# Feed-forward weight quantization interleaved with the first feed-forward token tile, and the output projection run at the end of its own query tile

## The diff under test

The steps that quantize w1 and w2 leave the preparation stage. Three pairs of them (one step of w1, one of w2) are emitted ahead of the first feed-forward, and one more pair ahead of each `ft` step of its first token tile, three steps ahead of the slab that the `ft` step uses. These steps have two buffers for the quantized rows and two for the transposed ones (laid over the W3 slabs, so the first W3 load waits until they are done), use two of the three load buffers, and copy out of one PSUM bank, on ScalarE alone, where before two banks took turns on ScalarE and VectorE. The quantization of w3 stays where it was. The output projection of a query tile is emitted right at the end of that tile. (`emit_ffn` becomes a generator so that the pairs can be emitted between its steps.)

```diff
@@ prep_steps
-                    i = ws_ctr[0] % 3
-                    it = tt_ctr[0] % 4
+                    i = ws_ctr[0] % nqn
+                    it = tt_ctr[0] % ntt
...
-                                deps=[dep0f(), ws_tok[i]], key="ws%d" % i)
+                                deps=[dep0f(), ws_tok[i % 3]], key="ws%d" % (i % 3))
...
-                        bk = pvb_ctr[0] % 2
+                        bk = banks[pvb_ctr[0] % len(banks)]
...
@@ build_program
-    s_w1 = prep_steps("w1", w1_in, QW1, F, D, CGD, True, 0, dep_t)
-    s_w2 = prep_steps("w2", w2_in, QW2, F, D, CGD, True, 1, dep_t)
-    for s1, s2 in zip(s_w1, s_w2):
-        s1()
-        s2()
     for s3 in prep_steps("w3", w3_in, QW3, D, F, W3CG, True, 2, dep_t):
         s3()
...
@@ emit_ffn
             for ft in range(FC):
+                yield ("ft", tt, ft)
...
             for dt in range(DC):
+                yield ("dt", tt, dt)
...
-                             + [w3_tok[sl], phase_dep], key="w3s%d" % sl)
+                             + [w3_tok[sl], phase_dep,
+                                (w3dep[0] if w3dep else None)],
+                             key="w3s%d" % sl)
...
+    GB = WAR0 + 4 * D
+    QN_B = [ARB[:, GB + j * CGD:GB + (j + 1) * CGD] for j in range(2)]
+    TT_B = [ARB[:, GB + (2 + j) * CGD:GB + (3 + j) * CGD] for j in range(2)]
...
+    s_w1 = prep_steps("w1", w1_in, QW1, F, D, CGD, True, 0, dep_t,
+                      QN=QN_B, TTL=TT_B, qn_t=qnb_tok, tt_t=ttb_tok,
+                      banks=(0,), dkey="dumpb")
+    s_w2 = prep_steps("w2", w2_in, QW2, F, D, CGD, True, 1, dep_t,
+                      QN=QN_B, TTL=TT_B, qn_t=qnb_tok, tt_t=ttb_tok,
+                      banks=(0,), dkey="dumpb")
     phase_f1 = p.join() + p.dma_join()
-    emit_ffn(False, phase_f1)
+    w3dep_box = [None]
+    LEAD = 3
+    n_emitted = [0]
+
+    def emit_pairs_upto(k):
+        while n_emitted[0] < min(FC, k):
+            s_w1[n_emitted[0]]()
+            s_w2[n_emitted[0]]()
+            n_emitted[0] += 1
+
+    emit_pairs_upto(LEAD)
+    for marker in emit_ffn(False, phase_f1, w3dep=w3dep_box):
+        kind, tt, idx = marker
+        if tt == 0 and kind == "ft":
+            emit_pairs_upto(idx + 1 + LEAD)
+        elif w3dep_box[0] is None and (kind == "dt" or tt > 0):
+            emit_pairs_upto(FC)
+            w3dep_box[0] = (p.join()
+                            + [(p.dsem[k2], p.dcnt[k2]) for k2 in
+                               ("dumpb0", "dumpb1") if k2 in p.dsem])
...
@@ emit_attention
-            if pending_wo[0] is not None:
-                o3_war = pending_wo[0]()
-                pending_wo[0] = None
...
-            pending_wo[0] = mk_wo
-        if pending_wo[0] is not None:
-            o3_war = pending_wo[0]()
-            pending_wo[0] = None
+            o3_war = mk_wo()
```

More of the change, by code:

```diff
@@ L25, in small_cfg @@
 def small_cfg():
-    return dict(S=1024, D=512, F=768, HD=128, NKV=1, theta=1e4,
+    return dict(S=1024, D=512, F=1024, HD=128, NKV=1, theta=1e4,
                 TT=512, ncores=2)
@@ L299, in build_program, with prep_steps @@
     TTILE = [ARB[:, (3 + i) * PCG:(4 + i) * PCG] for i in range(4)]
-    def prep_steps(name, src_ap, dst_ap, rows, cols, CG, quant, thr_idx, dep0f):
+    def prep_steps(name, src_ap, dst_ap, rows, cols, CG, quant, thr_idx, dep0f,
+                   QN=None, TTL=None, qn_t=None, tt_t=None, banks=(0, 1),
+                   dkey="dump"):
+        QN = QN if QN is not None else QNAT
+        TTL = TTL if TTL is not None else TTILE
+        qn_t = qn_t if qn_t is not None else qn_tok
+        tt_t = tt_t if tt_t is not None else tt_tok
+        nqn = len(QN)
+        ntt = len(TTL)
         NRC = rows // P
@@ L313, in step @@
                     t_l = p.dma("sync", lambda e, i=i, rc=rc, cg=cg:
-                                e.dma_start(out=WS[i][:, 0:CG],
+                                e.dma_start(out=WS[i % 3][:, 0:CG],
                                             in_=src_ap[rc * P:(rc + 1) * P,
                                                        cg * CG:(cg + 1) * CG]),
-                                deps=[dep0f(), ws_tok[i]], key="ws%d" % i)
+                                deps=[dep0f(), ws_tok[i % 3]], key="ws%d" % (i % 3))
                     if quant:
                         p.op("dve", lambda e, i=i: e.tensor_scalar(
-                            out=QNAT[i][:, 0:CG], in0=WS[i][:, 0:CG],
+                            out=QN[i][:, 0:CG], in0=WS[i % 3][:, 0:CG],
                             scalar1=thr[:, thr_idx:thr_idx + 1], scalar2=None,
-                            op0=ALU.is_ge), deps=[t_l, qn_tok[i]])
+                            op0=ALU.is_ge), deps=[t_l, qn_t[i]])
                         t_q = p.op("dve", lambda e, i=i: e.scalar_tensor_tensor(
-                            out=QNAT[i][:, 0:CG], in0=WS[i][:, 0:CG],
+                            out=QN[i][:, 0:CG], in0=WS[i % 3][:, 0:CG],
                             scalar=thr[:, 4 + thr_idx:5 + thr_idx],
-                            in1=QNAT[i][:, 0:CG], op0=ALU.is_le,
+                            in1=QN[i][:, 0:CG], op0=ALU.is_le,
                             op1=ALU.subtract))
@@ L329, in step @@
                         t_q = p.op("dve", lambda e, i=i: e.tensor_copy(
-                            out=QNAT[i][:, 0:CG], in_=WS[i][:, 0:CG]),
-                            deps=[t_l, qn_tok[i]])
-                    ws_tok[i] = t_q
+                            out=QN[i][:, 0:CG], in_=WS[i % 3][:, 0:CG]),
+                            deps=[t_l, qn_t[i]])
+                    ws_tok[i % 3] = t_q
                     evs = []
@@ L341, in step @@
                         if first:
-                            tdeps.append(tt_tok[it])
+                            tdeps.append(tt_t[it])
                             first = False
@@ L345, in step @@
                             e.transpose(PSX[:, k * 128:(k + 1) * 128],
-                                        QNAT[i][:, (r0 + k) * 128:(r0 + k + 1) * 128],
+                                        QN[i][:, (r0 + k) * 128:(r0 + k + 1) * 128],
                                         idn[:])
@@ L350, in mk_pe @@
                         def mk_pe(e, it=it, r0=r0, rn=rn, PSX=PSX, bk=bk):
-                            dst = TTILE[it][:, r0 * 128:(r0 + rn) * 128]
+                            dst = TTL[it][:, r0 * 128:(r0 + rn) * 128]
                             if bk == 0:
@@ L358, in step @@
                         evs.append(ev)
-                    qn_tok[i] = evs
+                    qn_t[i] = evs
                     t_d = p.dma("pool", lambda e, it=it, rc=rc, cg=cg:
@@ L363, in step @@
                                                cg * CG:(cg + 1) * CG],
-                                    in_=TTILE[it][:, 0:CG]),
-                                deps=evs, key="dump%d" % it)
-                    tt_tok[it] = t_d
+                                    in_=TTL[it][:, 0:CG]),
+                                deps=evs, key="%s%d" % (dkey, it))
+                    tt_t[it] = t_d
                     dump_tok[(name, rc, cg)] = t_d
@@ L462, in build_program, with emit_ffn @@
     W3S = [ARB[:, WAR0 + 4 * D + k * F:WAR0 + 4 * D + (k + 1) * F] for k in range(2)]
-    def emit_ffn(final, phase_dep):
+    def emit_ffn(final, phase_dep, w3dep=None, out_box=None):
         w1_tok = [None, None]
@@ L602, in emit_ffn @@
                     last_out = t_w
-        return last_out
-    phase_f1 = p.join() + p.dma_join()
-    emit_ffn(False, phase_f1)
+        if out_box is not None:
+            out_box[0] = last_out
+    GB = WAR0 + 4 * D
+    QN_B = [ARB[:, GB + j * CGD:GB + (j + 1) * CGD] for j in range(2)]
+    TT_B = [ARB[:, GB + (2 + j) * CGD:GB + (3 + j) * CGD] for j in range(2)]
+    assert 4 * CGD <= 2 * F
+    qnb_tok = [None, None]
+    ttb_tok = [None, None]
+    s_w1 = prep_steps("w1", w1_in, QW1, F, D, CGD, True, 0, dep_t,
[4 more added lines that the diff above has]
+                      banks=(0,), dkey="dumpb")
+    phase_f1 = p.join() + p.dma_join()
+    w3dep_box = [None]
[16 more added lines that the diff above has]
+                               ("dumpb0", "dumpb1") if k2 in p.dsem])
     if debug:
@@ L996, in build_program @@
     phase_f2 = p.join() + p.dma_join()
-    last_out = emit_ffn(True, phase_f2)
+    ob = [None]
+    for _ in emit_ffn(True, phase_f2, out_box=ob):
+        pass
+    last_out = ob[0]
     p.barrier_wait("pool", p.dma_join())
```

## What the kernel has to compute

```python
def _quantize(w):
    gamma = jnp.mean(jnp.abs(w))
    return jnp.clip(jnp.round(w / (gamma + EPS)), -1.0, 1.0)
def _bitlinear(x, w):
    return jnp.matmul(x, _quantize(w).T)
def _L0_ffn_ref(x, w1, w2, w3):            # w1, w2: 5632 x 2048, w3: 2048 x 5632
    hidden = jax.nn.sigmoid(_bitlinear(x, w1)) * _bitlinear(x, w2)
    return _bitlinear(hidden, w3)
# x: 8 x 2048 x 2048 float32; causal attention, 16 heads, 4 key/value heads, head size 128
x = x + 0.5 * _L0_ffn_ref(_layernorm(x), w1, w2, w3)
x = x + _L0_attn_ref(_layernorm(x), Wq, Wk, Wv, Wo)
x = x + 0.5 * _L0_ffn_ref(_layernorm(x), w1, w2, w3)
```

## The kernel as it stood

| what | value |
|---|---|
| time, median of 5 runs | 9111.64 us (9064.39 to 9402.64) |
| profiled execution: its own time / span of the slowest core | 8748.59 us / 8747.1 us |
| spans of the 8 cores | 8736.6 to 8747.1 us |
| busy: PE / DVE / ACT / POOL | 63% / 22% / 19% / 11% |
| chain that ended last: PE / DVE / issue / ACT / DMA / POOL | 61% / 12% / 9% / 7% / 6% / 3% |
| HBM read / written | 961.65 MB / 106.95 MB |

### Its profile

One profiled execution on the slowest core, in us unless ns is written; L12 is line 12 of the kernel. 1 busy time (PEld: TensorE's weight loads), 2 busy tenths in 40 slices (PEclk: granted clock), 3 DMA queues, 4 the chain that ended last, 5 costly groups with the idle time before them and its releaser, 6 DMA issues.

```text
span 8747.1 us, 97374 instructions; the slowest of 8 cores (8736.6 to 8747.1 us)
## 1 busy us (share of the span) xinstructions
PE 5551.5 (63%) x27860; PEld 2710.4 (31%) x27860; DVE 1929.3 (22%) x3325; ACT 1700.8 (19%) x2290; POOL 995.4 (11%) x1540
## 2 busy tenths in 40 slices
PE   1112222498898979954445364465457979989798
PEld 0101222243443434422122222222223434434343
DVE  1115665310101011023222232232321011010100
ACT  4441111100101010012222314323431010010100
POOL 0001111110110101000111102212221101011010
PEclk9999999999998989977667585586668989989899
DMA  9996666443343424300010020020003434434344
GB/s 307 326 329 242 222 218 208 148 152 133 123 146 112 153 103 153 142 33 13 27 46 32 1 77 1 1 66 12 1 15 108 153 121 153 155 119 156 118 154 140
DMA packets 247079, 1074.93 MB, mean 123 GB/s; under 512 B 25633, under 2 KB 58402, under 8 KB 194850
## 3 DMA queue, kind: packets, MB, share of 16 engines
q0 software_dynamic: 161792, 711.01, 23.3%
q1 hardware_dynamic: 84770, 357.69, 12.7%
HBM read 961.65 MB, written 106.95 MB: 122 GB/s over the span
## 4 chain that ended last, share of the span: by engine, by line
PE 61%; DVE 12%; issue 9%; ACT 7%; DMA 6%; POOL 3%; DVEq 1%; ACTq 0%; POOLq 0%; SPq 0%
PE PSF L512 14%; PE PSF L551 14%; PE PSF L520 14%; DVE ARB L323 4%; POOL ARB L872 3%; PE PSG L771 3%; PE PSG L953 3%; DMA ARF<-gsh 2%; DVE ARB L319 2%; PE PSW L345 2%; DVE stats L439 2%; PE PSG L908 2%; PE PSB L883 2%; DVE ARF L837 2%; PE PSF L821 1%
## 5 line engine op out<-in xcount | busy, mean ns | idle before, releaser
L512 PE MATMUL PSF<-ARB 128*128 128x512 bf16 x5632 | 1290.9, 383 | 14.6 <-ACT ARB L490 8.6
L520 PE MATMUL PSF<-ARB 128*128 128x512 bf16 x5632 | 1273.0, 379 | 0.0
L551 PE MATMUL PSF<-ARB 128*128 128x512 bf16 x5632 | 1236.0, 379 | 9.1 <-DVE ARB L531 8.9
L345 PE MATMUL PSW<-idn,ARB 128*128 128x128 bf16 x1536 | 194.2, 306 | 1310.4 <-DVE ARB L323 759.1
L512 PEld LDWEIGHTS PSF<-ARB 128*128 128x128 bf16 x5632 | 554.8, 99 | 692.8 <-issue 40.3
L520 PEld LDWEIGHTS PSF<-ARB 128*128 128x128 bf16 x5632 | 551.1, 98 | 664.5
L551 PEld LDWEIGHTS PSF<-ARB 128*128 128x128 bf16 x5632 | 541.8, 98 | 658.5 <-issue 13.3
L531 DVE TENSOR_TENSOR ARB<-ARB,PSF 128x512 bf16<-128x512 bf16 x352 | 242.1, 688 | 2260.2 <-PE PSF L520 2260.2
L527 ACT ACTIVATE ARB<-PSF 128x512 bf16<-128x512 f32 x352 | 210.2, 597 | 2160.8 <-PE PSF L512 2160.7
L883 PE MATMUL PSB<-idn,ARB 128*128 128x128 bf16 x1280 | 162.4, 299 | 713.7 <-POOL ARB L872 713.7
L345 PEld LDWEIGHTS PSW<-idn,ARB 128*128 128x128 bf16 x1536 | 148.6, 138 | 1355.6 <-issue 1355.6
(11 more groups left out here) (98 smaller groups left out, 4568.9 us busy)
## 6 DMA issues: line engine op xcount, KB each, us to landing
ARB<-QW POOLq DMA_DIRECT2D x704, 512.0 KB, 3.9
ARB<-QW POOLq DMA_DIRECT2D x128, 1408.0 KB, 6.6
ARF<-gsh SPq DMA_DIRECT2D x132, 1024.0 KB, 8.7
ARF<-w SPq DMA_DIRECT2D x88, 1024.0 KB, 5.2
QW<-ARB POOLq DMA_DIRECT2D x88, 512.0 KB, 3.4
ARF<-w SPq DMA_DIRECT2D x64, 704.0 KB, 4.6
ARB<-AWQ POOLq DMA_DIRECT2D x64, 512.0 KB, 3.6
ARB<-AWO POOLq DMA_DIRECT2D x64, 512.0 KB, 3.6
```

The source lines that it names most:

```text
L345: e.transpose(PSX[:, k * 128:(k + 1) * 128], QNAT[i][:, (r0 + k) * 128:(r0 + k + 1) * 128], idn[:])
L512: e.matmul(PSF[:, q1 + 0:q1 + TT], W1S[sl][:, k * 128:(k + 1) * 128], HFM[:, k * TT:(k + 1) * TT], start=(k == 0), stop=(k == DC - 1))
L520: e.matmul(PSF[:, q2:q2 + TT], W2S[sl][:, k * 128:(k + 1) * 128], HFM[:, k * TT:(k + 1) * TT], start=(k == 0), stop=(k == DC - 1))
L551: e.matmul(PSF[:, q3:q3 + TT], W3S[sl][:, hc * 128:(hc + 1) * 128], HIDDEN[:, hc * TT:(hc + 1) * TT], start=(hc == 0), stop=(hc == FC - 1))
```

## Forecast, written ahead of the run

It took a chain through the engines' ordered lists, not TensorE's speed, to bound each round. The move's 1330 us against 925 (405 more) and some 15 for the output projection, part perhaps off again, gave 9520 us, range 9340 to 9670.

## Measured

New time over old: 1.0477, so slower.

The changed kernel took 1.0477 times as long as the kernel before (95% interval 1.0447 to 1.0507), 4.8% slower. The medians of all executions are 9365.75 us (9160.58 to 9783.48, 6 runs) and 9104.57 us (8749.29 to 9402.64, 10 runs). The profiled execution took 9160.58 us, span 9159.0 us on the slowest core, against 8747.1 us: 411.9 us more.

The account below looks back on a forecast made before the run.

Parts of the forecast that it names:

- The round: First token tile of the first feed-forward: one chain, 21 us before the matmuls and 9.8 us of them, about 31 us.
- a slab's landing: Within a round: a slab load lands in 3.9 us, 4.5 us beside the other traffic.
- That the lists are what serialises: Each round with a pair: the move overlaps little, because the engines' lists are in order; a round about 31 us.
- The strongest way to the other side: Rounds: quantization and matmuls overlap, TensorE bounds a round at about 12 us, kernel near 8750 us; no chance given.
- Traffic as the rival: Follow-up runs' rival, no chance given: shared DMA engines make slabs late; loads ahead of dumps give back under 100 us.
- Half-speed matmuls after the pause: Each round's matmuls start at half speed: the first 16 take 6.4 us instead of 3.4, so 32 need 9.8 us.
- The sum for the move: Preparation and first token tile: moving w1/w2 quantization takes 1330 us against 925, 405 us more.
- the first three pairs: Quantization pairs emitted ahead of the first feed-forward: 30 us of the 1330 us.
- the last three steps: Last three steps of the first token tile: 21 us of the 1330 us.
- the W3 load: W3 load of the first feed-forward, delayed by the move: 8 us of the 1330 us.
- The output projection: Attention: it waits for its first slab after each query tile, adding some 15 us in all.

## Afterwards

### Why the prediction was right

The main cause: each of the steps with a pair ahead of it, in the first token tile, became one chain through VectorE, TensorE, ScalarE, GpSimd and the DMA engines, 30.7 us a round, because every engine takes its list in the order of emission and the pair to be quantized stands, on each list, between one step's multiply and the next step's matmuls. So the stretch from the first feed-forward's first matmul to its first with W3 grew by 959 us (307.9 to 1266.8), while the preparation lost only 579 us. Of this chain one link was taken out by itself, the slab load that stands behind the dump: with the two slab loads issued ahead of the dumps, and nothing else changed, the span fell from 9159.0 to 8797.5 us.

- **The time.** Predicted 9520 us, 408 us above the time before; the spans grew by 411.9 us, the ratio is 1.0477 where 1.0448 was forecast. That it came this close is partly luck: the move was priced 25 us too high and the output projection 11 us too low, and the forecast took 12 us off its own sum of 405 and 15 with no more reason than that some of it may come again.
- **The round.** Predicted about 31 us, 21 us ahead of the matmuls and 9.8 us of them. Measured 30.7 us, on average as in the round read: 1.0 us for the multiply with its wait, 4.2 us until the first transposes, 9.3 us of transposes and copies, 6.7 us until the slab has landed, 9.6 us of matmuls. The 4.5 us forecast for a slab's landing beside other traffic had no row behind it; the median in the tile was 4.9 us. How much of the 9.3 us the change from two PSUM banks to one costs was not tested.
- **That the lists are what serialises.** Predicted from the program's order, and shown twice: by the loads moved ahead (rounds of 22 us), and by the pair emitted between a step's matmuls and its multiply with the loads a step ahead, which took rounds of 15.4 us and spans of 8527 to 8565 us, faster than the kernel before (8736.6 to 8747.1). The Trainium skill's page "PSUM — Partial Sum Buffer", section "Engine vs sequencer instructions", calls the queues of ScalarE, VectorE and GpSimd strict FIFO and says that matmuls start in program order. The trace agrees: in a round the slab load was issued 1.16 us after the dump of a pair that it has nothing to do with, as the next entry of GpSimd's list.
- **The strongest way to the other side.** It was that quantization and matmuls overlap after all, a round bound by TensorE at about 12 us, time near 8750 us. It doesn't happen in this order. Where the order allowed it (the pair between matmuls and multiply), TensorE's own list set a round at 15.4 us, not 12, and the spans fell by some 200 us, not 360: in each round TensorE waited about 4 us for ScalarE's copies, and the first 16 matmuls still started slow (4.7 to 6.1 us).
- **Traffic as the rival.** The DMA engines moved 137 GB/s in the changed kernel's rounds and 274 GB/s in the rounds of 15.4 us, with the same bytes. They had room; a slab load then took 10.3 us to land instead of 4.9, and TensorE did not wait for it.
- **Half-speed matmuls after the pause.** Predicted from the first matmuls of the kernel before, 6.4 us for 16; the clock row of that trace reads 1.00 there, so in it only the duration shows the slow start. Measured about 6 us in each round (6.10 in the one read) against 3.62 us for the next 16, at a granted clock of 0.50 (1.2 GHz) and then 1.00 (2.4 GHz). Sixteen filler matmuls in the pause brought the step's own to 3.61 us in most rounds and took some 75 us off those 1267 us from the first matmul to the first with W3. The page "TensorE: Matmul & The Clock Gate" of the Trainium skill, section "Loop structure matters more than you think", says that a long DMA wait between matmuls makes them run cold. The trace agrees only in part: the matmuls after the wait are slow, but the clock was at 0.50 before the wait began, from the pause in which VectorE quantized and through the transposes; with the wait gone the first 16 still took 498 ns each, against 561 with it and 379 for the next 16.
- **The sum for the move.** Predicted 405 us, measured 380. The forecast was 1330 us with the change (41 rounds 1270, the first three pairs 30, the last three steps 21, the W3 load 8) against 925 us before. Measured were some 1313 against 933. Before, the 88 steps took 625 us (687.6 to 1312.7) and the tile 308 us. After, the way from the last copy of w3 to the first matmul, with the three first pairs and the first round's pair, grew by 47 us (46.6 to 93.2), where 51 were forecast, and the tile took 1266.8 us: 40 rounds, 1228 us, then the matmuls of the last four steps and the wait for W3, 39 us. No step of the sum failed. The largest error is the round, 30.7 us instead of 31, some 12 us over 40 rounds; the time before was 8 us too low.
- **The output projection.** Predicted 15 us, because each first slab would be waited for; measured 26 us, and that reason was wrong. TensorE hardly waited for the slab. On core 0, after the first query tile (last matmuls of the attention, the output projection's first, its last transposes, the next query projection):

```profile
4846.87 1.23 PE L952 MATMUL PSG<-ARB 128*128 128x512 bf16 x4 [0.89 <-ACT ARB L925]
...
4849.10 1.87 PE L989 MATMUL PSG<-ARB 128*128 128x512 bf16 x4 [1.01 <-ACT ARB L961]
4851.19 3.85 PE L989 MATMUL PSG<-ARB 128*128 128x512 bf16 x11 [0.22 <-issue]
...
4928.67 0.38 PE L1003 MATMUL PSW<-idn,ARB 128*128 128x128 bf16 x4 [1.00 <-ACT ARB L997]
...
4968.59 5.73 PE L810 MATMUL PSG<-ARB 128*128 128x512 bf16 x15 [1.80 <-ACT ARB L798]
```

  The same boundary of the kernel before, where the query projection comes next:

```profile
4464.22 1.23 PE L916 MATMUL PSG<-ARB 128*128 128x512 bf16 x4 [0.89 <-ACT ARB L889]
...
4501.32 5.89 PE L771 MATMUL PSG<-ARB 128*128 128x512 bf16 x15 [1.80 <-ACT ARB L759]
```

  There are now two slow starts, the projection's first 16 matmuls (about 6 us instead of 3.6) and the queries' as before. From the start of the last matmuls of one piece to the start of the next piece there are two gaps, 2.2 us and 39.9 us, where one of 37.1 us stood. Together that is some 7 of the nearly 9 us per boundary that 26 us make over three boundaries; the rest was not traced. With the projection held back again the stage took 2476.8 us, as before the change (2478.0).

### What to carry to other kernels

Moving work from a stage of its own into a loop hides it only if no engine's list puts the new work between a result and the next step's input: go through each list in the order of emission, DMA issues included, and follow one round. A prefetch is lost as soon as its issue stands behind a store that waits for computation on the same queue; issue the next loads first. Price the matmuls after each new pause at the lower clock, and ask what was warm before a reorder.

### What was not expected of the hardware

Extra matmuls made the kernel shorter: 704 fillers, run while TensorE had only a slab to wait for, took some 75 us off the first token tile of the first feed-forward. Eight transposes took 1.01 us in the changed kernel's rounds, at a granted clock of 0.50, but 0.61 us at 1.00 when they followed 32 matmuls without a pause. And taking the wait for the slab away did not warm the matmuls: the clock had fallen before it, while VectorE quantized and TensorE had nothing to do, and it stayed at 0.50 through the transposes in between.
